# One ReLU of a strip moved two phases earlier in ScalarE's order, and the parameters asked for by the queue that brings the image rows

## The diff under test

The request for `small` goes from ScalarE's queue to SyncE's, in front of the first image rows, and SyncE no longer waits for it to land before it asks for them. On ScalarE the input ReLU of group 1 for strip n moves: it stood behind the write-out of group 2 (the first of a strip's three), and now stands behind the write-out of group 1 (the third) of the strip before. The ReLU of group 2 stays behind the write-out of group 0, the second. The ReLU of group 1 for strip 2 goes to the end of the last depthwise phase of strip 0. All instructions are the same in kind, size and number.

```diff
         @block.sync
         def _(sp):
+            sp.dma_start(small[:, :], small_in).then_inc(small_loaded, 16)
             slot, rows = relu_rows(0)
-            sp.wait_ge(small_loaded, 16)
             for g in range(GROUPS):
                 sp.dma_start(flat_rows(g, slot, rows), x[:, g, 0:rows * PITCH]).then_inc(first_loaded[g], 16)
...
         @block.scalar
         def _(act):
-            act.dma_start(small[:, :], small_in).then_inc(small_loaded, 16)
             act.wait_ge(setup, 1)
...
                     if not early and not ends_layer(t):
                         begin_zv(t + 1, g)
+                    if t == 0 and g == 2:
+                        relu_input(2, 1)
                 else:
                     write_out(m, t, g)
-                    if layer(t) == 0 and not ends_layer(t) and pw_order(t).index(g) + 1 < GROUPS:
-                        relu_input(strip(t) + 2, pw_order(t).index(g) + 1)
+                    if layer(t) == 0 and g == 0:
+                        relu_input(strip(t) + 2, 2)
+                    if layer(t) == 0 and g == 1:
+                        relu_input(strip(t) + 3, 1)
```

## The computation

```
y = relu(x)
y = conv3x3_depthwise(y, dw_kernel) + dw_bias      # SAME padding, one 3x3 filter per channel
y = conv1x1(y, pw_kernel) + pw_bias                # 96 -> 96 channels
inv = gamma * rsqrt(moving_var + 0.001)
x = y * inv + (beta - moving_mean * inv)
```

## The kernel as it stood

| what | value |
|---|---|
| median of 3 runs | 698.62 us |
| profiled execution: its time / its span on the slowest core | 699.23 us / 697.3 us |
| TensorE busy | 649.1 us (93%) |
| VectorE busy | 575.8 us (83%) |
| ScalarE busy | 465.5 us (67%) |
| input ReLUs on ScalarE (L429) | 14 of 1749 ns mean, 24.5 us |
| TensorE's longest wait for VectorE's `zv` (L329), ended at 49.21 us | 5.4 us |
| TensorE and VectorE busy from 11 to 50 us | 29.84 and 36.72 of 39.00 us |
| TensorE and VectorE busy from 97 to 120 us | 21.85 and 21.75 of 23.00 us |
| mean granted TensorE clock, core 2 | 0.979 |

### One profiled run, no edit

How to read it: one execution, slowest core, us unless ns; L and a number is a source line. 1 busy time by engine, 2 the same in 40 slices (tenths; PEclk the granted TensorE clock), 3 DMA queues, 4 the chain that set the end, 5 groups by cost and what they waited for, 6 DMA issues and landing times.

```text
span 697.3 us, 32669 instructions; the slowest of 8 cores (694.2 to 697.3 us)
## 1 busy us (share of the span) xinstructions
PE 649.1 (93%) x15744; PEld 304.5 (44%) x15744; DVE 575.8 (83%) x396; ACT 465.5 (67%) x269; POOL 11.6 (2%) x22
## 2 busy tenths in 40 slices
PE   3869999999997999999999799999999799999995
PEld 1324444445452444444444254444545244454442
DVE  4999999995299999999279999999729999899930
ACT  3776887776755576766585486676675557776744
POOL 1000000001000000000100000000100000000000
PEclk9989999999998999999999999999999899999998
DMA  7832343300000000000000000000000122233336
GB/s 209 297 109 108 110 153 117 123 3 4 3 19 2 18 3 3 4 4 3 3 18 4 2 19 3 3 4 3 3 4 18 56 104 113 113 144 122 121 150 212
DMA packets 8915, 43.73 MB, mean 63 GB/s; under 512 B 1040, under 2 KB 3408, under 8 KB 8400
## 3 DMA queue, kind: packets, MB, share of 16 engines
q1 hardware_dynamic: 8640, 41.54, 17.1%
q10 hardware_dynamic: 144, 0.11, 0.1%
HBM read 20.74 MB, written 19.35 MB: 58 GB/s over the span
## 4 chain that ended last, share of the span: by engine, by line
PE 73%; DVE 17%; issue 4%; ACT 3%; DMA 1%; ACTq 0%; DVEq 0%
PE ps L320 38%; PE ps L404 25%; DVE zv L547 13%; PE ps L329 11%; DVE zv L574 4%; ACT zv L442 1%; DMA img<-x_dram 1%; ACT img L470 1%; ACT z L455 1%; DVE img L534 0%; DMA small<-small_dram 0%; ACTq L67 0%; DVEq L587 0%; ACTq L460 0%; DVEq L556 0%
## 5 line engine op out<-in xcount | busy, mean ns | idle before, releaser
L547 DVE SCALAR_TENSOR_TENSOR zv<-img,small,zv 128x1792 f32<-128x1792 f32 (+1 forms) x176 | 357.3, 2066 | 65.3 <-ACT zv L442 64.5
L320 PE MATMUL ps<-img,diag 32*64 32x448 f32 (+1 forms) x7424 | 356.8, 548 | 17.9 <-DVE img L534 11.8
L455 ACT ACTIVATE z<-ps 128x1792 f32<-128x1792 f32 x84 | 139.8, 1665 | 170.7 <-PE ps L329 146.6
L320 PEld LDWEIGHTS ps<-img,diag 32*64 32x64 f32 (+1 forms) x7424 | 140.3, 124 | 217.3 <-issue 190.8
L404 PE MATMUL ps<-z,pw_bn 32*32 32x448 f32 (+1 forms) x5376 | 233.4, 541 | 0.4 <-issue 0.4
L574 DVE SCALAR_TENSOR_TENSOR zv<-img,small,zv 128x896 f32<-128x896 f32 x192 | 212.9, 1151 | 1.0
L442 ACT ACTIVATE zv<-img,small 128x1792 f32<-128x1792 f32 x84 | 157.4, 1874 | 27.7 <-PE ps L329 15.5
L470 ACT ACTIVATE img<-ps,bias,scale 128x1792 f32<-128x1792 f32 (+1 forms) x85 | 155.2, 1827 | 24.0 <-PE ps L404 24.0
L404 PEld LDWEIGHTS ps<-z,pw_bn 32*32 32x32 f32 (+1 forms) x5376 | 111.7, 117 | 103.9 <-issue 80.5
L329 PE MATMUL ps<-zv,small 32*32 32x448 f32 x2688 | 125.3, 563 | 21.2 <-DVE zv L547 20.9
L329 PEld LDWEIGHTS ps<-zv,small 32*32 32x32 f32 x2688 | 48.6, 104 | 59.3 <-issue 35.9
(11 more groups left out here) (19 smaller groups left out, 4.9 us busy)
## 6 DMA issues: line engine op xcount, KB each, us to landing
out_dram<-img SPq DMA_DIRECT2D x20, 900.0 KB, 4.1
img<-x_dram SPq DMA_DIRECT2D x18, 900.0 KB, 6.0
img<-x_dram SPq DMA_DIRECT2D x3, 1125.0 KB, 11.2
out_dram<-img SPq DMA_DIRECT2D x4, 225.0 KB, 4.8
pw_bn<-pw_dram SPq DMA_DIRECT2D x1, 576.0 KB, 16.0
halo<-img SPq DMA_DIRECT2D x3, 112.0 KB, 2.0
img<-img SPq DMA_DIRECT2D x3, 112.0 KB, 2.0
halo<-img SPq DMA_DIRECT2D x3, 84.0 KB, 3.8
```

The costliest lines, as they stand in the source:

```text
L320: return nc.tensor.matmul(to, weights, row_pair(part, l, g, row, dx), start=start, stop=stop)
L455: nc.scalar.activation(z[:, q % Z_SLOTS, :, :], ps[m % 2][:, :, 0:BLK], ACT.Copy).then_inc(z_ready, 1)
L547: nc.vector.scalar_tensor_tensor(out=to, in0=src, scalar=tap_weight(layer(t), g, tap), in1=to, op0=ALU.mult, op1=ALU.add).then_inc(sem, 1)
```

## A guess before measuring

VectorE was taken to set the pace from 10.4 to 49 us, then TensorE through layer 0. The sum was 698.6 - 1.3 (head) - 3.3 (waits) + 0.3 (VectorE) = 694.3 us, range 692.3 to 697.0 us.

## On the chip

Run time went down by 0.69%.

The kernel after takes 693.4 us (median of 5 runs, lowest 692.35) against 698.62 us before. That is 5.2 us less by the medians. The ratio, without the one run of each kernel that took over 50 us longer, is 0.9931, with a 95% interval of 0.9918 to 0.9943, which is 4.8 us. The profiled execution took 692.35 us, with a span of 690.4 us on the slowest core; that of before took 699.23 us. So the two profiled executions lie 6.9 us apart, 1.7 us more than the medians, and what is read from them has to be apportioned with care.

The account below looks back on a forecast made before the run.

Parts of the forecast that it names:

- The new place is free: Layer 0, behind the write-out: the moved ReLU's 1.69 us fit ScalarE's 2.35 us idle time before the next copy.
- The four waits are worth 3.3 us: Layer 0 strips: TensorE's wait for the PSUM bank copy goes entirely in each of four strips, saving 3.3 us.
- VectorE would take back 0.3 us: Layer 0 strips: VectorE, with 21.75 us of work in about 21.9 us, just keeps up; 0.3 us off the gain.
- The head gives 1.3 us: Kernel start: first image rows, asked for at about 1.2 us, land about 1.3 us sooner; VectorE's chain gains 1.3 us.

## Review

### Why the prediction was right, and where its terms were off

**The main cause.** Most of the 5.2 us, 4.5 us of them, come from the place of one ReLU in ScalarE's order; the other 0.7 us lie ahead of these strips, where both parts of the change may act, and were not apportioned. Before, ScalarE did a ReLU of 1.69 us for a later strip and only then the copy that empties the PSUM bank TensorE needs next, and in each of four strips of layer 0 TensorE stood for up to 1.2 us. (A strip is the time from one copy of group 0 to that of the next strip.) With the ReLU moved into a gap of ScalarE's and nothing else changed, a strip took 21.84 us at its shortest in place of 23.26 us. With the request for the parameters moved and nothing else changed, it stayed at 23.26 us. With half of the ReLU moved it took 22.51 us, and the wait fell from 1.17 to 0.41 us. All three are read on cores with a granted clock of 1.00 in these strips. At the end of the kernel, cores at a clock of 0.977 or more took 693.2 us before, 693.9 us with the request alone and 689.9 us with the ReLU alone, as means of 12, 4 and 6 executions in one job.

**The new place is free: right.** The forecast was that 1.69 us fit into ScalarE's gap of 2.35 us ahead of the next copy, with 0.6 us to spare. The trace after shows 0.75 us of idle left there, and a run with the moved ReLU cut to 64 columns had strips no shorter at their shortest (21.84 us).

**The four waits are worth 3.3 us: mis-sized.** That was the sum of the waits that the profile gives TensorE on core 2: 1.17, 1.15, 0.29 and 0.69 us. The strips got 4.5 us shorter (93.31 to 88.79 us over four, means of 8 cores), and could have got 5.6 us (4 x 1.41). The sum is short for two reasons. First, the last two waits are not small because the ReLU cost less there. In the third of these strips TensorE had already stood for 0.60 us shortly before, for another reason, and the strip still took 23.25 us; the fourth took 24.06 us. The core whose four waits were least disturbed, in the kernel with the request alone moved, shows 4.5 us for the same strips. Second, the waits' sum counts from the end of TensorE's last matmul to the start of the next. But where TensorE doesn't wait, the next group starts before the last one ends: behind this same pointwise phase it starts 2.25 us after the phase's start in the trace after (75.01 to 77.26 us), while the phase is busy for 2.46 us. Before, it started 3.62 us after (77.02 to 80.64 us). So a strip lost 1.37 us there, and 1.41 us in all, for a wait shown as 1.17 us. In the trace before the same distance behind the pointwise phase that follows was 2.30 us (85.91 to 88.21 us), so that part of the price could have been read. These are rows of the kernel before, core 2:

```profile
77.02 2.46 PE L404 MATMUL ps<-z,pw_bn 32*64 32x448 f32 x48
80.64 4.27 PE L320 MATMUL ps<-img,diag 32*64 32x448 f32 x96 [1.17 <-ACT z L455]
...
85.91 2.51 PE L404 MATMUL ps<-z,pw_bn 32*64 32x448 f32 x48
88.21 4.23 PE L320 MATMUL ps<-img,diag 32*64 32x448 f32 x96
...
123.60 1.01 PE L320 MATMUL ps<-img,diag 32*64 32x448 f32 x16 [0.60 <-issue]
...
127.15 4.28 PE L320 MATMUL ps<-img,diag 32*64 32x448 f32 x96 [0.29 <-ACT z L455]
```

**VectorE would take back 0.3 us: wrong.** The forecast set VectorE's 21.75 us of work against a strip of some 21.9 us and took that for a limit. In a strip of 21.85 us of the kernel after, VectorE is busy for 21.66 us (core 2, from 90.09 us), yet TensorE waits for it on no core between 55 and 170 us. VectorE works ahead of TensorE, so its own idle time shrank and TensorE never saw it.

Something else took back 1.1 us over four strips (5.6 - 4.5). Of the six strips that took over 22.7 us after, five have a stop of TensorE of 0.5 to 1.1 us for which the profile shows no releaser ("issue"); most of the smaller excesses show no idle time. One such stop falls at the same place in every kernel, though not on every core, ahead of the last 16 matmuls of a group in the third of the four strips. Here it is before (core 7), with half of the ReLU moved (core 5) and after (core 5):

```profile
123.98 1.01 PE L320 MATMUL ps<-img,diag 32*64 32x448 f32 x16 [0.99 <-issue]
...
122.09 1.01 PE L320 MATMUL ps<-img,diag 32*64 32x448 f32 x16 [1.28 <-issue]
...
120.33 1.01 PE L320 MATMUL ps<-img,diag 32*64 32x448 f32 x16 [1.13 <-issue]
```

Before, the stop of 0.99 us cost nothing: the strip took 23.25 us, and the profile lists no wait for the copy in it. With half of the ReLU moved the stop of 1.28 us made the strip 23.39 us in place of 22.51 us, 0.88 us of it. After, the stop of 1.13 us made it 23.22 us in place of 21.84 us, 1.38 us and so all of it. So the wait for ScalarE hid the stop, and with the wait gone the stop costs at least its full length. That fits the spread: 27 of 32 strips lie at 23.25 to 23.27 us before and 30 of 32 at 22.50 to 22.54 us with the half, while after they run from 21.84 to 23.93 us. What makes the stops is open.

**The head gives 1.3 us: mis-sized.** The rows are asked for 1.6 us sooner (1.20 against 2.78 us), and 0.3 us was set off for sharing the queue, for which no row was given. From request to landing they took 7.4 us as the mean of the cores, where it had been 6.6 us, so they came into use 0.84 us sooner (9.54 to 8.70 us), and the first of the four strips began 0.67 us sooner (69.31 to 68.64 us). Over five traces with the old request and five with the new one, 40 cores each, it is 0.6 us (9.45 to 8.86 us). With the request alone moved, no gain shows at the end of the kernel (693.9 against 693.2 us, as above), so what is left of it there is not known. The Trainium skill, DMA: Bandwidth & Descriptors, section "Issuing engines are not separate DMA queues", says that requests of different engines run on the same 16 DMA engines, and that issuing from several at once only saves the sequencer's time to initiate them. The trace agrees on that time: the parameters' issue takes 0.37 us on one queue and 0.38 us on the other, while the rows were asked for 1.6 us sooner. A kernel that keeps the request on ScalarE's queue and only drops the wait was not run.

The sum was 694.3 us and the time is 693.4 us: the strips' gain was put 1.2 us too small, 0.3 us were taken off for VectorE for nothing, and the head's gain was put about 0.6 us too large. The errors ran against each other, so the total came out closer than its terms; that part is luck.

### What to carry to other kernels

Price a wait of a pipelined engine from start to start of its groups, against the same distance where it doesn't wait, and not by the idle time that the profile gives. A wait that repeats can hide other stops, so its shown length may be short in some rounds, and taking it away lets those stops be seen. Where an in-order engine empties the buffers of the bottleneck, anything it does for later belongs behind the copy that ends the bottleneck's wait, in a gap whose idle time and whose data's landing can both be read from the trace. An engine that is 99% busy isn't a limit while it runs a phase ahead; look for the bottleneck's waits on it before taking a term off.

### What was not expected of the hardware

On cores with a granted TensorE clock of 0.81 in layer 0 the strips took 26.03 to 26.75 us, nearly always 26.23, whether the whole ReLU, half of it or none stood ahead of the copy. The wait isn't there: TensorE is busy all of the time. Its phases are longer, and ScalarE's work in a strip is not (18.6 us in 26 us here, 18.5 us in 23 us at a full clock). With the parameters alone moved, the windows of core 0 show it (us; then busy time and count of PE, PEld, DVE, ACT and POOL; granted clock; DMA share; GB/s):

```profile
97.00:123.00 26.00, 26.00 (x555) 11.60 (x543) 21.75 (x15) 18.61 (x12) 0.00 (x0) 0.81 0.33 109
```

Core 6 of the same execution, at a full clock, stood idle for 1.15 of 23 us:

```profile
91.00:114.00 23.00, 21.85 (x559) 10.43 (x538) 21.50 (x15) 18.47 (x11) 0.00 (x0) 1.00 0.37 123
```

So what the ReLU's move gives depends on the clock: 1.41 us a strip at 1.00, and nothing at 0.81.

The price of a wait above the idle time shown for it was not expected either: 1.37 us for 1.17 us, and with half the ReLU 0.62 us for 0.41 us (73.32 to 76.19 us is 2.87 us, less the 2.25 us of a phase without a wait). Both times it is some 0.2 us more, the overlap of one group's end with the next one's start.
